# Layer 0's self attention in layer 3's turned form, and layer 3's keys laid at another point of vector's order

**Trace summary.** The page is one execution under the profiler, slowest core; times in us unless marked ns, Lnnn a source line. Parts: engine busy times, 40 slices in busy tenths (PEclk is TensorE's granted clock), DMA queues, the critical chain, the costliest instruction groups (busy, mean ns, idle before and its releaser), DMA issues. The chain is left out here.

```text
span 10365.2 us, 171318 instructions
## 1 busy us (share of the span) xinstructions
PE 7433.7 (72%) x53625; PEld 5196.4 (50%) x53625; DVE 6598.3 (64%) x16959; ACT 4048.7 (39%) x10431; POOL 1958.7 (19%) x2632
## 2 busy tenths in 40 slices
PE   6999899989964554796616000487777768879999
PEld 5777677756643443574212000266555557755554
DVE  5777555566656666786786788567557744446564
ACT  2444355533333333444315000077667734422222
POOL 2333222200000000120000466155325500000000
PEclk9999899999965555798857555577789978889999
DMA  0000000000000000000001100100000000000000
GB/s 29 0 0 0 10 14 13 10 17 1 0 2 0 0 0 0 15 8 6 0 0 50 61 0 0 36 0 0 4 3 0 0 14 0 0 20 1 0 0 17
DMA packets 106635, 85.73 MB, mean 8 GB/s; under 512 B 31755, under 2 KB 95442, under 8 KB 105298
## 3 DMA queue, kind: packets, MB, share of 16 engines
q1 hardware_dynamic: 106096, 80.46, 2.7%
q10 hardware_dynamic: 290, 2.59, 0.1%
HBM read 56.26 MB, written 22.54 MB: 8 GB/s over the span
## 5 line engine op out<-in xcount | busy, mean ns | idle before, releaser
L2435 ACT ACTIVATE L_ffn_act<-L_ffn_g 128x512 f32<-128x512 f32 x608 | 363.1, 597 | 1366.8 <-PE L_ffn_u L2502 1326.8
L2335 DVE TENSOR_TENSOR L_ffn_hid<-L_ffn_act,L_ffn_u 128x512 f32<-128x512 f32 x576 | 396.1, 688 | 583.6 <-ACT L_ffn_act L2435 538.9
L2458 PEld LDWEIGHTS L_ffn_y<-L_ffn_w_d,L_ffn_hid 128*128 128x128 f32 x4864 | 604.8, 191 | 184.1 <-issue 112.6
L2500 PE MATMUL L_ffn_g<-L_ffn_xT,L_ffn_w_g 128*128 128x512 f32 x1344 | 696.0, 600 | 0.9 <-ACT L_ffn_xT L2413 0.9
L3806 PE MATMUL L_attn_out_y<-L_attn_out_w_o,L_attn_out_ot 128*128 128x128 f32 x128 | 50.9, 501 | 893.4 <-ACT L_attn_out_ot L3795 893.4
L2458 PE MATMUL L_ffn_y<-L_ffn_w_d,L_ffn_hid 128*128 128x128 f32 x4864 | 676.0, 282 | 17.9 <-DVE L_ffn_hid L2337 16.2
L2502 PE MATMUL L_ffn_u<-L_ffn_xT,L_ffn_w_u 128*128 128x512 f32 x1216 | 622.1, 593 | 0.0
L352 POOL TENSOR_TENSOR L_attn_hrstd<-L_attn_hvar,L_attn_minus_half 128x32 f32<-128x32 f32 x64 | 347.5, 5430 | 807.1 <-DVE L_attn_hvar L422 807.1
L3806 PEld LDWEIGHTS L_attn_out_y<-L_attn_out_w_o,L_attn_out_ot 128*128 128x128 f32 x128 | 32.0, 310 | 909.3 <-ACT L_attn_out_ot L3795 895.2
L969 POOL TENSOR_TENSOR L_xattn_xn<-x_all,rstd_all 128x128 f32 (+1 forms) x64 | 25.5, 398 | 2197.1 <-ACT L_xattn_keys L1073 2197.1
L2337 DVE TENSOR_TENSOR L_ffn_hid<-L_ffn_hid,L_ffn_wb 128x512 f32<-128x512 f32 x576 | 396.4, 688 | 64.7
(11 more groups left out here) (666 smaller groups left out, 20680.5 us busy)
## 6 DMA issues: line engine op xcount, KB each, us to landing
L_xattn_kraw<-in_ctx_slots SPq DMA_DIRECT2D x64, 77.0 KB, 2.4
L_xattn_vmain<-in_ctx SPq DMA_DIRECT2D x128, 32.0 KB
L_xattn_vrest<-in_ctx SPq DMA_DIRECT2D x256, 6.5 KB
L_xattn_rzd<-L_xattn_rz SPq DMA_DIRECT2D x64, 64.0 KB, 1.9
L_attn_scratch_q<-L_attn_in_conv_q SPq DMA_DIRECT2D x16, 256.0 KB, 2.4
L_attn_scratch_k<-L_attn_in_conv_k SPq DMA_DIRECT2D x16, 256.0 KB, 2.8
L_attn_scratch_v<-L_attn_in_conv_v SPq DMA_DIRECT2D x16, 256.0 KB, 3.1
L_attn_rec_k<-L_attn_scratch_k SPq DMA_DIRECT2D x1, 4096.0 KB
```

The costliest lines, as they stand in the source:

```text
L2335: chain.link(dve.tensor_tensor(hid[j][:, :], act_t[j][:, :], up[j][:, :], ALU.mult))
L2435: act.activation(act_t[j][:, :], gp[j][:, :], ACT.Silu).then_inc(s["act_ready"], 1)
L2458: last = pe.matmul(yp[:, t, :], hid[j][:, t * P:(t + 1) * P], w["w_d"][:, k, :], start=(k == 0 and t == 0), stop=(gated and k == NCHK - 1) ...
L2500: last = pe.matmul(gp[j][:, :], w["w_g"][:, k, :], xT[p][:, :], start=True, stop=True)
```

**Starting point.**

| what | value |
|---|---|
| time, median of 3 | 10396.55 us (10386.69 to 10397.31) |
| profiled execution | 10366.95 us, span 10365.2 us |
| TensorE busy | 7433.7 us (72%) |
| VectorE busy | 6598.3 us (64%) |
| ScalarE busy | 4048.7 us (39%) |
| GpSimd busy | 1958.7 us (19%) |
| mean granted TensorE clock | 0.808 |

**Reference program.**

```python
xn = layernorm(x)
q, k, v = heads(xn @ Wq.T), heads(xn @ Wk.T), heads(xn @ Wv.T)
q, k = layernorm(q) * q_gamma + q_beta, layernorm(k) * k_gamma + k_beta   # over the 8 features of a head
q = q * cos + rotate_half(q) * sin;  k = k * cos + rotate_half(k) * sin
p = softmax(where(causal, q @ k.T / sqrt(8), -inf))
x = x + merge(p @ v) @ Wo.T + bo
```

**Modification.** Layer 0 now calls `turned_attention` (its `latent=False` branch) and gets the weights in that form: w_ab holds the projections for q, k and for their swapped pairs side by side, with head means taken out once at the start. In this branch the value product comes right beside TURN, keys are laid before the queries are copied, and the squares for the variance are taken by ScalarE. In both branches the division by the row sums comes first in VectorE's step. In layer 3 the placing product moves from slot -3 to -5 and the laying of keys to slot -4, between the maxima and the clip, and the latent goes to the fourth part of the front bank.

```diff
-    NORMALISE, TURN, PROJECT, SECOND, VARIANCE, MIX, VALUE, PLACE = -15, -12, -10, -9, -8, -5, -5, -3
+    NORMALISE, TURN, PROJECT, SECOND, VARIANCE, MIX, VALUE = -15, -12, -10, -9, -8, -5, -8
+    PLACE, LAY = (-5, -4) if latent else (-3, -3)
...
+            def divide(chain, b):
+                need(dve, "pv_done", b)
+                chain.link(dve.reciprocal(rz[:, :], misc[:, 1, :]))
+                need(dve, "y_done", b, 1, 0)
+                dve.tensor_tensor(oT[:, :], misc[:, 0, :], rz[:, :], ALU.mult).then_inc(s["o_ready"], 1)
...
+            def lay_keys(b):
+                need(dve, "placed_done", b)
+                if latent:
+                    need(dve, "v_ready", b)
+                    need(dve, "lat_ready", b, 1, 2)
+                need(dve, "scores_done", b, 2, -2)
+                dve.tensor_tensor(kblk[b[1] % 2][:, :, :], spread(front[:, 1, :], 1, 4), spread(w["own_rows"][:, :], 2, P),
+                                  ALU.mult).then_inc(s["k_ready"], 1)
...
                 for c in range(NS):
+                    done = item(b, c, DIVIDE)
+                    if done:
+                        divide(chain, done)
                     if latent:
-                        if real(b):
-                            clip(b, c)
                         now, k = quad(b, c, 1)
                         if now:
                             maxima(now, k)
+                        nxt = item(b, c, LAY)
+                        if nxt:
+                            lay_keys(nxt)
+                        if real(b):
+                            clip(b, c)
...
-                        need(act, "placed_done", nxt, 1, -1)
-                        act.activation(latT[nxt[1] % 2][:, :], front[0:SLOT, 2, :], ACT.Copy).then_inc(s["lat_ready"], 1)
+                        need(act, "placed_done", nxt, 1, 0)
+                        act.activation(latT[nxt[1] % 2][:, :], front[0:SLOT, 3, :], ACT.Copy).then_inc(s["lat_ready"], 1)
...
                     if nxt and not latent:
-                        need(act, "placed_done", nxt)
+                        need(act, "k_ready", nxt)
                         need(act, "scores_done", nxt, 2, 2 - 2 * U)
                         act.activation(q[nxt[1] % U][:, :], front[:, 0, :], ACT.Copy).then_inc(s["q_ready"], 1)
...
+                    nxt = None if latent else item(b, c, VALUE)
+                    if nxt:
+                        need(pe, "sq_ready", nxt)
+                        need(pe, "q_ready", nxt, 1, -1)
+                        mm(front[:, 2, :], xT[nxt[1] % 2][:, :], W("w_v")[:, :]).then_inc(s["v_done"], 1)
                     nxt = item(b, c, TURN)
...
+                    nxt = item(b, c, SECOND) if latent else None
+                    if nxt:
+                        need(pe, "kv_ready", nxt)
+                        need(pe, "q_ready", nxt)
+                        mm(front[0:SLOT, 3, :], W("w_down")[:, :], kvT[:, :]).then_inc(s["lat_done"], 1)
...
-                    nxt = item(b, c, SECOND) if latent else item(b, c, VALUE)
...
             if tag == "L0_attn":
-                softmax_attention(nc, core, dram, tag, heads_norm=True)
+                turned_attention(nc, core, dram, tag)
...
-    a[t + "w_qkv"] = np.concatenate([x[t + n].T for n in ("Wq", "Wk", "Wv")], axis=1)
...
+    a.update(turned_layout(t, x, rotary=True))
```

More of the change, by code:

```diff
@@ L1882, in clip, with residual @@
                                   -1e4, 1e4, ALU.max, ALU.min).then_inc(s["clipped"], 1)
+            def divide(chain, b):
[3 more added lines that the diff above has]
+                dve.tensor_tensor(oT[:, :], misc[:, 0, :], rz[:, :], ALU.mult).then_inc(s["o_ready"], 1)
+            def residual(chain, b):
+                n = number(b)
+                need(dve, "y_done", b)
+                chain.link(dve.tensor_tensor(core.x[:, n, :], core.x[:, n, :], misc[:, 2, :], ALU.add))
+                take_stats(dve, chain, core, n, bn, mv).then_inc(s["y_added"], 1)
+            def lay_keys(b):
[6 more added lines that the diff above has]
+                                  ALU.mult).then_inc(s["k_ready"], 1)
             def body(b, chain):
@@ L1914, in body @@
                            .then_inc(s["var_ready"], 1)
-                    nxt = item(b, c, PLACE)
+                    nxt = None if latent else item(b, c, LAY)
                     if nxt:
[L1917 to L1927, removed]
+                        lay_keys(nxt)
                     done = item(b, c, OUT)
                     if done:
[L1930 to L1933, removed]
+                        residual(chain, done)
                 return chain
@@ L1994, in body @@
                         need(act, "placed_done" if latent else "v_done", nxt)
+                        need(act, "lat_done" if latent else "xt_done", nxt, 1, 2)
                         need(act, "pv_done", nxt, 1, 1 - U)
@@ L2072, in body @@
                         need(pe, "xn_ready", nxt)
-                        need(pe, "lat_ready" if latent else "sq_ready", nxt, 1, 0)
-                        if not latent:
-                            need(pe, "v_ready", nxt, 1, -1)
-                        pe.transpose(front[:, 0, :], xn[nxt[1] % 2][:, :], core.ident[:, :]).then_inc(s["xt_done"], 1)
+                        if latent:
+                            need(pe, "lat_ready", nxt, 1, 0)
+                            need(pe, "k_ready", nxt, 1, -1)
+                        else:
+                            need(pe, "sq_ready", nxt, 1, 0)
+                        pe.transpose(front[:, 0, :], xn[nxt[1] % 2][:, :], core.ident[:, :]).then_inc(s["xt_done"], 1)
+                    nxt = item(b, c, SECOND) if latent else None
[3 more added lines that the diff above has]
+                        mm(front[0:SLOT, 3, :], W("w_down")[:, :], kvT[:, :]).then_inc(s["lat_done"], 1)
                     nxt = item(b, c, PLACE)
@@ L2079, in body @@
                         e = nxt[1] % 2
[L2080 to L2083, removed]
                         if latent:
                             need(pe, "lat_ready", nxt)
+                            need(pe, "k_ready", nxt, 1, 0)
                             mm(front[:, 1, :], W("w_up")[:, 0:P], latT[e][:, :])
@@ L2089, in body @@
                             need(pe, "placed_ready", nxt)
+                            need(pe, "xt_ready", nxt, 1, 3)
+                            need(pe, "v_ready", nxt, 1, 2)
+                            need(pe, "q_ready", nxt, 1, 0)
                             for a in range(2):
@@ L2097, in body @@
                         need(pe, "xt_ready", nxt)
-                        need(pe, "k_ready", nxt, 1, -1)
                         if latent:
+                            need(pe, "k_ready", nxt, 1, -1)
                             mm(front[:, 0, :], W("w_q")[:, :], xT[e][:, :])
@@ L2103, in body @@
                         else:
+                            need(pe, "q_ready", nxt, 1, -1)
+                            need(pe, "v_ready", nxt, 1, 0)
                             last = mm(front[:, :, :].rearrange("p a t -> p (a t)"), xT[e][:, :], W("w_ab")[:, :])
                         last.then_inc(s["projected"], 1)
-                    nxt = item(b, c, SECOND) if latent else item(b, c, VALUE)
[L2107 to L2114, removed]
                     done = item(b, c, WEIGH)
@@ L4274, in layout @@
     t = "L0_attn_"
-    a[t + "w_qkv"] = np.concatenate([x[t + n].T for n in ("Wq", "Wk", "Wv")], axis=1)
-    a[t + "gb"] = np.tile(np.concatenate([x[t + n] for n in ("q_gamma", "k_gamma", "q_beta", "k_beta")]), (P, 1))
-    a[t + "w_o"], a[t + "b_o"] = x[t + "Wo"].T, x[t + "bo"][None]
+    a.update(turned_layout(t, x, rotary=True))
     t = "L0_xattn_"
```

**Predicted.** TensorE was taken to set layer 0's pace. From 10396 us the forecast took 288 for layer 0, added 20 for filling and emptying, and took 38 for layer 3: 10090 us, 8 in 10 between 9960 and 10220.

**After the run.** Change in run time: -3.2%.

The changed kernel takes 10090.84 us (median of 4, 10077.41 to 10101.53) against 10396.93 us: ratio 0.9677, interval 0.9618 to 0.9736. Faster, by about 306 us, and 0.84 us from the forecast. The two terms behind the total are far from the forecast ones, though.

What follows compares the result with a forecast made beforehand.

Steps and rivals of the forecast that it cites:

- The two terms behind the total: Forecast gains of the two edited stages: 288 us in layer 0 and 38 us in layer 3.
- 12.5 us per sequence forecast: Layer 0's attention in the turned form: 11.1 us of TensorE work at 89% busy, down from 17.0 us per sequence.
- 288 us forecast: Layer 0's gain over 64 sequences, each going from 17.0 to 12.5 us.
- The sum of TensorE's work per sequence: Layer 0: layer 3's 7.8 us plus 1.56, 1.24 and 0.5 us of additions, making 11.1 us.
- the four causal products: Layer 0, TensorE: four products at 391 ns each, adding 1.56 us per sequence to layer 3's work.
- 0.5 us for layer 0's projection, values, two transposes and bias: Layer 0, TensorE: estimated extra per sequence over the six small products of layer 3 that these replace.
- 89%: TensorE's busy share in the new layer 0, taken between layer 0's 95% and layer 3's 75%.
- 38 us of gain forecast: Layer 3's changed orders: 0.6 us back per sequence of VectorE's 1.37 us wait.
- as waits elsewhere: Layer 3: the rest of VectorE's 1.37 us wait per sequence, beyond the 0.6 us gained, was to return elsewhere.
- The fill of 20 us: Layer 0: filling and emptying the longer walk was to cost about 20 us.
- The rival: Layer 0: shared-bank chain including the power sets 18 us per sequence; stage loses 64 us, kernel about 10450; no separate chance.

**Why the prediction was right in its total and wrong in its terms.**

The total came out (10090 forecast, 10090.8 measured) because two errors cancelled; that it came out to the microsecond is luck. The main cause of the measured gain is layer 0: its stage shrank from 1088 to 576 us, 512 us, while layer 3's grew from 657 to 869 us. With layer 3's stage alone put back as before the kernel took 9889.4 us, so the change without its layer 3 part gains about 497 us, and that part gives some 200 us back.

**Layer 0: 12.5 us per sequence forecast, 9.09 measured; 288 us forecast, 512 found.** That TensorE sets the pace was right: it is busy 391.83 of 400 us, and 398.67 with layer 3's stage put back, where layer 0 is the same and the trace lacks no product. Two terms were mis-sized. The sum of TensorE's work per sequence was 11.1 us and is 398.67/44 = 9.1. I had counted the four causal products by the mean of one, 1.56 us, where two in a row overlap and the four cost 53.2/44 = 1.2. I had added 0.5 us for layer 0's projection, values, two transposes and bias, where they take 97.0/44 = 2.2 us, less than the 119.2/50 = 2.4 us of the six small products of layer 3. These two make up about half of the 2 us; the rest was not split. And the share of the time that TensorE is busy, 89%, taken between two other orders, was over 99%.

**That share is the work of the order, which I had not priced.** I argued from the form. But the turned form with the old order in both layers (division last in VectorE's step, the value product behind the projection, queries copied ahead of the keys) took 10297.0 us, only 90 us below the kernel before. Layer 0 then takes 15.1 us per sequence: TensorE's in-order program stands 2.0 us for the division and 1.3 us for the squares that the value product waits for, and runs at a granted clock of 0.82. The orders inside layer 0 are worth the other 408 us (10297.0 against 9889.4), 362 of them in the stage's own stretch. Division first is about half of it: with it alone put back late, layer 0 takes 11.8 us per sequence and its stretch 177 us more. The other 185 us, for the values and the keys, were not split, and what such orders would give the old form was not run.

**Layer 3: 38 us of gain forecast, 211 us of loss measured.** VectorE waited 1.37 us per sequence for the values before it laid the keys; I took 0.6 us of it as gained and let the rest return "as waits elsewhere". That last step failed: what returned was more than the whole wait. Two orders were judged by the wait that they remove and not by the one that they make. The maxima of four heads now stand right behind the clip whose decay product they need, and GpSimd's 1.27 us for that product, hidden before behind the next clip, lies open: 121.8 us over 44 sequences, where it was 10.7 us over 50. The division at the head of the step meets TensorE's weighted sums before they are done: 112.6 us over 44, where it was nothing. VectorE's own work is 352.62/44 = 8.0 us; 8.0 + 2.8 + 2.6 is 13.4 of the 13.6 us. With the clip put back ahead of the maxima the kernel took 9954.2 us, with the division put back late 9952.3 us, with both 9783.6 us. So the maxima ahead of the clip cost 169 us alone, the division first 171 us alone, and the two together 307 us. The earlier keys, from whose wait I had taken the 38 us, are worth 106 us when they stand alone (9783.6 against 9889.4 us).

The Trainium skill (PSUM — Partial Sum Buffer, "Engine vs sequencer instructions") calls the queues of ScalarE, VectorE and GpSimd strictly first in, first out. The trace agrees: at 7608.86 us VectorE stands 1.38 us for the decay product that the next maxima need, while the clip behind them, whose scores and buffer were ready by 7607.24 us, starts only at 7610.84 us.

**The fill of 20 us** was mostly not there: layer 0's first exponential comes 6 us later than before, and the stage ends some 7 us behind its last one in both forms. The rival, a chain through the one PSUM bank that the front products share, at 18 us per sequence, did not come: TensorE is over 98% busy, and GpSimd with its 5.44 us power 83%.

**One move, two signs.** Division first costs VectorE a wait in both layers, 50.7/45 = 1.1 us and 2.6 us. In layer 0 VectorE has room (304.65 of 400 us busy) and the move takes a wait of 1.8 us out of TensorE, which sets the pace: 177 us gained in the stage. In layer 3 VectorE's chain sets the pace: 171 us lost.

**What to carry to other kernels.**

Where engines run in order, price a moved block by the wait that it makes in its new place, not only by the one that it leaves: a consumer right behind the request to another engine lays that engine's whole latency open, and one independent block between them can hide it (here 121.8 us of wait over 44 sequences became 6.6 us over 35). Ask which engine's chain sets the pace before choosing who waits: the same move gained in one stage and lost as much in the next. A forecast that hits the total should still be checked stage by stage; here a gain of 512 us hid a loss of 211 us, and the change without its two costly orders in layer 3 takes 9783.6 us.

**What the runs showed of the hardware that was not expected.**

The cost of a wait of TensorE can be more than the wait. In layer 3 the same eight score records took 1.14 us in the kernel before, after 0.64 us of idle time, and 2.09 us in the changed kernel, after 2.70 us of idle time. The granted clock of that stretch is 0.75, a mix of the full level (2.4 GHz) and the half (1.2 GHz); with both costly orders undone it is 1.00. In layer 0 with the old order 3.3 us of waits per sequence stand beside 6.0 us of loss (15.1 against 9.1), at a clock of 0.82: TensorE's busy time there is 11.6 us per sequence instead of 9.1. The Trainium skill (TensorE: Matmul & The Clock Gate, "What's actually happening") has the clock throttled by default and released by activity; the trace agrees, with 1.00 where TensorE is over 98% busy and 0.75 where it stands 2.7 us before the scores of every sequence. The length of a wait alone does not tell the clock, though: layer 3 in its order of before stands 1.8 us in every sequence at a clock of 0.99, and with the clip put back ahead of the maxima its longest wait is 1.3 us and the clock 0.84. What made the difference was not worked out.

Four score products over 32 rows each cost no more than two: layer 3's four took 1.14 us (8 records) in the kernel before, layer 0's two 1.13 us (4 records) in the changed one:

```profile
308.12 1.13 PE L2022 MATMUL L_attn_scores<-L_attn_kblk,L_attn_q 32*128 32x512 f32 x4
```

So layer 0 pays 99.9/44 = 2.3 us per sequence where layer 3 pays 1.24, which the forecast had counted on. The two also differ in that layer 0's add to the causal product that stands there already; what that costs was not run.
